# V of the first block projected first, four V staging tiles, and a new order on VectorE in an attention + feed-forward kernel

### What is the reference?

```python
Q = (x @ Wq.T).reshape(b, s, h, hd)          # x: [16, 2048, 1024], 16 heads of 64
K = (x @ Wk.T).reshape(b, s, h, hd)
V = (x @ Wv.T).reshape(b, s, h, hd)
scores = jnp.einsum('bshd,bstd->bsht', Q, K) / math.sqrt(hd)   # 16 x 16, within one token
attn = jax.nn.softmax(scores, axis=-1)
out = jnp.einsum('bsht,bstd->bshd', attn, V).reshape(b, s, dm) @ Wfc.T
x = _layernorm(x + out)
# feed-forward: gf from the mean over tokens of x, then three cycles of
#   tf = sigmoid(gelu(gelu(gelu(out@w1+b1)@w2+b2)@w3+b3)@w4+b4)
#   coupling = 0.1 + adaptive_range * (0.7*gf + 0.3*tf - 0.5) * 2
#   out = out + coupling * [p_r, -p_i, -o_r, o_i](out)
x = _layernorm(x + out)
```

### What does the change do?

- The 14 loads ahead of the slots come in the order x, wv, wq, wk. Block 0's V is projected first; each of its four stores is issued behind one load of wk, and its gathers behind the last load.
- Slots 0 to 15 project 40 chunks (V, Q, K of block 0, V and Q of block 1) where they projected 32 (without Q of block 1). In block 1 the eight slots that held Q and K hold one chunk of K each.
- Four staging tiles Vs for two, in room that attT gives up (2 tiles of attT for 4).
- VectorE: the normalisation comes before the residual; the second half of the residual and the statistics move to the next slot; x1_bf, the cast of the weighted sum and the sum over tokens (token_sum) are last. In two slots of four the cast of the weighted sum is done by ScalarE.
- GpSimd: rstd and the loads of x stand at other slots, three weight loads of the global net move from slot 128 to 132, and the coefficients take fewer steps with wider operands. The slots are 148.

```diff
+AV_ACT = (0, 1)
+R0 = [3] * 4 + [2] * 8 + [3] * 4
+NSLOT = 148
...
-            for ch in (2 * p, 2 * p + 1):
-                add_dense("QKVV"[ch // 8], ch // 24, ch % 8, t)
+            for ch in range(sum(R0[:p]), sum(R0[:p + 1])):
+                add_dense("VQKVQ"[ch // 8], ch // 24, ch % 8, t)
+        elif r == 1 and p in QKV_ORD:
+            if QKV_ORD[p] < 8:
+                add_dense("K", 1, QKV_ORD[p], t)
+            else:
+                add_dense("V", 2, 2 * QKV_ORD[p] - 16, t)
+                add_dense("V", 2, 2 * QKV_ORD[p] - 15, t)
...
-    Vs = [at("Vs%d" % i, 1024, BF16, 205056 + 2048 * i) for i in range(2)]
+    Vs = [at("Vs%d" % i, 1024, BF16, o) for i, o in enumerate((205056, 207104, 168192, 170240))]
...
-                if v >= 10:
-                    a.wait_ge(dVs[v % 2], 16 * (v // 2 - 2))
-                dst = Vp[v] if v < 8 else Vs[v % 2]
+                if v >= 8:
+                    a.wait_ge(dVs[v % 4], 16 * (b - 1))
+                dst = Vp[v] if v < 8 else Vs[v % 4]
... scalar_program, slot t
-            for i in d:
+            for i in d[:1]:
+                evict(i)
+            if 0 <= ut < NU and (t - LAG_FC) % 4 in AV_ACT:
+                evict_av(ut)
+            for i in d[1:]:
                 evict(i)
... vector_program, slot t
             if 0 <= u < NU:
                 negmax(u)
+            if 0 <= u - 1 < NU:
+                normalise(u - 1)
+            for i in late[1:]:
+                residual(i)
+            if late:
+                statistics(DENSE[late[0]][1])
             for i in fc[:1]:
                 residual(i)
-            if 0 <= u - 1 < NU:
-                normalise(u - 1)
-            if 0 <= ut < NU:
-                evict_av(ut)
-            for i in fc[1:]:
-                residual(i)
-            if fc:
-                statistics(DENSE[fc[0]][1])
-            jx = t - LAG_FC - 1
+            late = fc
+            jx = t - LAG_FC - 2
             if jx >= 0 and jx % 4 == 0 and jx // 4 < NT:
                 x1_bf(jx // 4)
-            if t - 1 in XSLOT:
+            if 0 <= ut < NU and (t - LAG_FC) % 4 not in AV_ACT:
+                evict_av(ut)
+            jr = t - LAG_FC - 7
+            if jr >= 0 and jr % 4 == 0 and jr // 4 < NT - 2:
+                token_sum(jr // 4)
+            if t - 1 in XSLOT and XSLOT[t - 1] >= NT - 2:
                 token_sum(XSLOT[t - 1])
... gpsimd_program
-            if t % 16 == 13 and t // 16 + 2 < NB:
-                load_x(t // 16 + 2)
+            if t % 16 == 0 and 2 <= t // 16 + 1 < NB:
+                load_x(t // 16 + 1)
...
+            jf = t - LAG_FC - 1
+            if jf >= 0 and jf % 4 == 0 and jf // 4 < NT:
+                rstd(jf // 4)
             if t == 128:
...
+            if t == 132:
                 g.dma_start(gw1[:, :], dgw1.ap()).then_inc(dW2, 16)
... sync_program
-                src = bass.AP((dwq, dwk, dwv)[(i - 2) // 4], (i - 2) % 4 * 256, [[8192, 128], [1024, 8], [1, 256]])
+                src = bass.AP((dwv, dwq, dwk)[(i - 2) // 4], (i - 2) % 4 * 256, [[8192, 128], [1024, 8], [1, 256]])
             s.dma_start(F0[i % 4][:, :], src).then_inc(dF[i % 4], 16)
+            if i >= 10:
+                store_v(i - 10)
+        gather_v(0)
         s.dma_start(pk[:, :], dpk.ap()).then_inc(dPK, 16)
...
-            if 9 <= t <= 16:
-                store_v(t - 9)
-            if t == 13:
-                gather_v(0)
-            if t == 17:
-                gather_v(1)
+            if 11 <= t <= 14:
+                store_v(t - 7)
...
-            if 2 <= b < NB and p == 0:
+            if 1 <= b < NB and p == 3:
                 gather_v(b)
```

More of the change, by code:

```diff
@@ L28 @@
 LAG_FC = 19
-XSLOT = {LAG_FC + 4 * j + (4 if j < NT - 2 else 2): j for j in range(NT)}
-NSLOT = 147
+XSLOT = {LAG_FC + 4 * j + (4 if j < NT - 2 else 3): j for j in range(NT)}
+AV_ACT = (0, 1)
+R0 = [3] * 4 + [2] * 8 + [3] * 4
+NSLOT = 148
 QKV_ORD = {0: 0, 1: 1, 2: 2, 4: 3, 5: 4, 6: 5, 8: 6, 9: 7, 10: 8, 12: 9, 13: 10, 14: 11}
@@ L130, in build_nc @@
     V2 = [at("V2%d" % i, 4160, BF16, 131072 + 8320 * i) for i in range(2)]
-    attT = at("attT", 4096, BF16, 164096)
+    attT = at("attT", 2048, BF16, 164096)
     Pe = [at("Pe%d" % i, 512, BF16, 172288 + 1024 * i) for i in range(2)]
@@ L233, in build_nc @@
     sTC, sGZ, dSZ, dOZ = sem("sTC"), sem("sGZ"), sems("dSZ", 4), sem("dOZ")
-    dXT, dQK, dVs, dVl = sems("dXT", 2), sems("dQK", 2), sems("dVs", 2), sems("dVl", 2)
+    dXT, dQK, dVs, dVl = sems("dXT", 2), sems("dQK", 2), sems("dVs", 4), sems("dVl", 2)
     dF, dWF, dVq = sems("dF", 4), sem("dWF"), sem("dVq")
@@ L318, in dense @@
             if a == 0 and kind in "QK" and c % 2 == 0:
-                te.wait_ge(sCV, (3 if kind == "Q" else 7) + c // 2)
+                te.wait_ge(sCV, (7 if kind == "Q" else 11) + c // 2)
             if a == 0 and kind == "V":
-                te.wait_ge(sCV, 12 + 2 * (c % 2))
+                te.wait_ge(sCV, 4 + 2 * (c % 2))
             out = DB[BANK[i]][:, :]
@@ L327, in dense @@
                 elif kind == "FC":
-                    l = attT[:, (a % 4) * 1024 + k * 128: (a % 4) * 1024 + k * 128 + 128]
+                    l = attT[:, (a % 2) * 1024 + k * 128: (a % 2) * 1024 + k * 128 + 128]
                     r = wfc[:, k * 1024 + c * 512: k * 1024 + c * 512 + 512]
@@ L436, in tensor_program @@
                 dense(i)
-            if t == NSLOT - 3:
+            if t == NSLOT - 4:
                 dense(N_ATT_DENSE)
@@ L546, in evict_pt, with evict_av @@
             a.activation(PT[u % 2][:, :], TBh[:, 0:512], AF.Copy).then_inc(sPT, 1)
+        def evict_av(u):
+            j = u // 4
+            a.wait_ge(sAV, u + 1)
+            if u % 4 == 0 and j >= 2:
+                a.wait_ge(sDN, IDX[("FC", j - 2, 1)] + 1)
+            a.activation(bass.AP(attT, (j % 2) * 1024 + (u % 4) * 32, [[2048, 64], [8, 4], [128, 8], [1, 8]]),
+                         bass.AP(AVB, 0, [[512, 64], [128, 4], [8, 8], [1, 8]]), AF.Copy).then_inc(sAVe, 1)
+            a.activation(bass.AP(attT, 64 * 2048 + (j % 2) * 1024 + (u % 4) * 32,
+                                 [[2048, 64], [8, 4], [128, 8], [1, 8]]),
+                         bass.AP(AVB, 64, [[512, 64], [128, 4], [8, 8], [1, 8]]), AF.Copy).then_inc(sAVo, 1)
         def evict_x1(j):
@@ L642, in scalar_program @@
                 evict_x1(XSLOT[t])
-            for i in d:
+            for i in d[:1]:
                 evict(i)
-            if t == NSLOT - 5:
+            if 0 <= ut < NU and (t - LAG_FC) % 4 in AV_ACT:
+                evict_av(ut)
+            for i in d[1:]:
+                evict(i)
+            if t == NSLOT - 6:
                 a.wait_ge(dPK, 16)
@@ L783, in evict_av @@
             v.wait_ge(sAV, u + 1)
-            if u % 4 == 0 and j >= 4:
-                v.wait_ge(sDN, IDX[("FC", j - 4, 1)] + 1)
-            v.tensor_copy(bass.AP(attT, (j % 4) * 1024 + (u % 4) * 32, [[4096, 64], [8, 4], [128, 8], [1, 8]]),
+            if u % 4 == 0 and j >= 2:
+                v.wait_ge(sDN, IDX[("FC", j - 2, 1)] + 1)
+            v.tensor_copy(bass.AP(attT, (j % 2) * 1024 + (u % 4) * 32, [[2048, 64], [8, 4], [128, 8], [1, 8]]),
                           bass.AP(AVB, 0, [[512, 64], [128, 4], [8, 8], [1, 8]])).then_inc(sAVe, 1)
-            v.tensor_copy(bass.AP(attT, 64 * 4096 + (j % 4) * 1024 + (u % 4) * 32,
-                                  [[4096, 64], [8, 4], [128, 8], [1, 8]]),
+            v.tensor_copy(bass.AP(attT, 64 * 2048 + (j % 2) * 1024 + (u % 4) * 32,
+                                  [[2048, 64], [8, 4], [128, 8], [1, 8]]),
                           bass.AP(AVB, 64, [[512, 64], [128, 4], [8, 8], [1, 8]])).then_inc(sAVo, 1)
@@ L896, in vector_program @@
             else:
-                w = (wq, wk, wv)[(i - 2) // 4]
+                w = (wv, wq, wk)[(i - 2) // 4]
                 v.tensor_copy(bass.AP(w, (i - 2) % 4 * 256, [[8192, 128], [1024, 8], [1, 256]]),
@@ L906, in vector_program @@
         v.tensor_scalar(cc[:, 3:4], pk[:, 22:23], 0.3, None, ALU.mult).then_inc(sCO, 1)
+        late = []
         for t in range(NSLOT):
@@ L991, in load_x @@
             if b == 2:
-                g.wait_ge(sDN, IDX[("V", 0, 7)] + 1)
+                g.wait_ge(sDN, IDX[("K", 0, 7)] + 1)
             if b >= 3:
@@ L1015, in agc, with two, both @@
                 return bass.AP(ag, 8 * n + o, [[NT * 2, 128], [2, 4]])
+            def two(i):
+                return bass.AP(ctmp, 4 * i, [[128, 128], [4, 2], [1, 4]])
+            def both(i):
+                return bass.AP(ctmp, 4 * i, [[128, 128], [0, 2], [1, 4]])
             g.wait_ge(sAG, 4 * n + 4)
@@ L1024, in coefficients @@
             g.tensor_tensor(w(4), w(2), agc(1), ALU.mult)
+            g.tensor_scalar(w(31), w(6), -1.0, None, ALU.mult)
             g.drain()
-            g.tensor_tensor(w(5), w(3), r, ALU.mult)
+            g.tensor_tensor(w(7), w(3), r, ALU.mult)
             g.drain()
-            g.tensor_scalar(w(10), w(5), 0.25, None, ALU.mult)
```

(59 more changed lines are left out.)

### What did one profiled run look like?

How to read it: one execution, slowest core, us unless ns; L and a number is a source line. 1 busy time by engine, 2 the same in 40 slices (tenths; PEclk the granted TensorE clock), 3 DMA queues, 4 the chain that set the end, 5 groups by cost and what they waited for, 6 DMA issues and landing times.

```text
span 1200.3 us, 22081 instructions; the slowest of 8 cores (1181.6 to 1200.3 us)
## 1 busy us (share of the span) xinstructions
PE 1043.0 (87%) x5936; PEld 512.7 (43%) x5936; DVE 746.9 (62%) x1359; ACT 733.0 (61%) x1938; POOL 164.1 (14%) x385
## 2 busy tenths in 40 slices
PE   2774998999999999899999769999999999999852
PEld 0332554555555555455554434444444444444320
DVE  1311676776777777667778664746666575747495
ACT  0222665656656666466666554758676767776755
POOL 0000000000000000000001001041505040405063
PEclk9977999999999999899999879999999999999976
DMA  9998876676876764756737422030515151422225
GB/s 216 266 159 117 147 159 112 162 158 135 177 142 151 172 132 98 148 134 151 163 102 171 120 74 62 1 89 5 152 43 153 38 140 59 118 72 71 71 106 193
DMA packets 212900, 148.24 MB, mean 123 GB/s; under 512 B 132759, under 2 KB 190359, under 8 KB 211102
## 3 DMA queue, kind: packets, MB, share of 16 engines
q1 hardware_dynamic: 210414, 132.25, 45.6%
q0 software_dynamic: 2368, 14.58, 6.7%
HBM read 94.23 MB, written 50.37 MB: 120 GB/s over the span
## 4 chain that ended last, share of the span: by engine, by line
PE 48%; DVE 17%; issue 15%; DMA 13%; ACT 4%; DVEq 1%; SPq 1%; POOL 0%; ACTq 0%; POOLq 0%
PE D L338 31%; DMA v_scr<-Vs 5%; PE S L360 5%; DVE tmp L843 3%; PE AV L360 2%; PE T L360 2%; DVE Z L860 2%; PE T L268 2%; PE AV L283 2%; DMA v_scr<-Vp 2%; DVE st L807 2%; DVE s L801 2%; DMA F<-wk 1%; DVE Pn L777 1%; DMA F<-xT 1%
## 5 line engine op out<-in xcount | busy, mean ns | idle before, releaser
L508 ACT ACTIVATE Pe<-S,nm 128x128 bf16<-128x128 f32 x512 | 182.4, 377 | 117.5 <-DVE nm L767 116.6
L338 PE MATMUL D<-xT,w 128*128 128x512 bf16 x768 | 186.9, 383 | 0.6
L338 PE MATMUL D<-xT,wq 128*128 128x512 bf16 x512 | 123.5, 387 | 23.8 <-DVE wq L898 23.8
L360 PE MATMUL S<-h,w 128*128 128x512 bf16 x384 | 116.7, 386 | 23.8 <-ACT h L572 23.6
L338 PE MATMUL D<-wv,xT 128*128 128x512 bf16 x512 | 124.4, 390 | 10.7 <-DVE wv L898 10.7
L338 PE MATMUL D<-wfc,attT 128*128 128x512 bf16 x512 | 130.3, 401 | 1.1 <-DVE attT L788 1.1
L767 DVE TENSOR_REDUCE nm<-S 128x4 f32<-128x512 f32 x128 | 88.2, 689 | 62.1 <-PE S L255 61.3
L338 PE MATMUL D<-xT,wk 128*128 128x512 bf16 x512 | 119.8, 378 | 3.5 <-DVE wk L898 3.5
L546 ACT ACTIVATE PT<-T 128x512 bf16<-128x512 bf16 x128 | 78.1, 610 | 60.6 <-PE T L268 60.3
L338 PEld LDWEIGHTS D<-xT,w 128*128 128x128 bf16 x768 | 74.7, 98 | 92.0 <-issue 6.4
L508 ACT ACTIVATION_READ_ACCUMULATOR Pe<-S,nm 128x1 f32 x512 | 109.9, 215 | 0.0
(11 more groups left out here) (138 smaller groups left out, 1739.3 us busy)
## 6 DMA issues: line engine op xcount, KB each, us to landing
xr<-xr SPq DMA_DIRECT2D x32, 512.0 KB, 6.0
s_scr<-s SPq DMA_DIRECT2D x32, 512.0 KB, 3.9
sL<-s_scr SPq DMA_DIRECT2D x28, 512.0 KB, 4.9
out<-oT SPq DMA_DIRECT2D x28, 384.0 KB, 4.3
QX<-Qs SPq DMA_DIRECT2D x32, 256.0 KB, 4.1
V<-v_scr SPq DMA_DIRECT2D x128, 64.0 KB
x_scr<-x1T SPq DMA_DIRECT2D x32, 256.0 KB, 5.5
xT<-x_scr SPq DMA_DIRECT2D x32, 256.0 KB, 4.4
```

What stands on the lines that cost most here:

```text
L338: mm = te.matmul(out, l, r, start=(k == 0), stop=(k == 7))
L360: mm = te.matmul(L2B[m][:, :], w2[:, k * 512 + m * 128: k * 512 + m * 128 + 128], h1[q % 2][:, k * 512:(k + 1) * 512], start=(k == 0), sto ...
L508: ins = a.activation(Pe[u % 2][:, g * 128:(g + 1) * 128], S[u % 2][:, g * 128:(g + 1) * 128], AF.Exp, bias=nm[:, j:j + 1], scale=1.0, accu ...
```

### How fast was the old version?

| what | before |
| --- | --- |
| time, median of 3 runs (lowest to highest) | 1202.13 us (1197.24 to 1212.41) |
| the profiled execution: its time; the span of its slowest core | 1201.87 us; 1200.3 us |
| spans of the 8 cores | 1181.6 to 1200.3 us |
| busy share of the span: TensorE, VectorE, ScalarE, GpSimd | 87%, 62%, 61%, 14% |
| mean share of the 16 DMA engines, 0 to 40 us, 40 to 80 us, 80 to 110 us | 0.92, 0.93, 0.95 |
| TensorE busy in 150 to 240 us, 240 to 330 us, 840 to 1020 us | 83.97 of 90, 84.77 of 90, 173.21 of 180 |
| exponentials of a slot on ScalarE | 4 x (377 + 215) ns |
| copy of the transposed softmax on ScalarE, once a slot | 610 ns |
| cast of the weighted sum on VectorE, twice a slot | 412 ns each |

### What was expected?

TensorE was taken to set the pace of the attention slots, with three kinds of stall on the path. 9 + 7 + 18 + 4 - 2 = 36 us off 1202 gave 1166 us, 8 times in 10 between 1143 and 1189 us.

### Did it help?

Faster: a run takes 4.8% less time than it did.

The changed kernel takes 1147.85 us (median of 4 runs) where the kernel before took 1203.70 us beside it: a ratio of 0.952, with an interval of 0.944 to 0.960. It is faster by 4.8%. One of the four runs, of 1195.63 us, had a lower granted clock on one die; medians count such runs, ratios leave them out. Its profiled execution took 1146.29 us, the spans of its cores lie between 1136.1 and 1144.5 us, and TensorE is busy for 89% of the slowest one (87% before), VectorE for 61%, ScalarE for 68% (61% before).

The account below looks back on a forecast made before the run.

Parts of the forecast that it names:

- V sent out early: Before the first weighted sum: TensorE's 17.6 us standstill for V's way through DRAM shrinks; 9 us of it kept as gain.
- Q of block 1 projected in the gap: Eight chunks of 1.74 us leave block 1's slots for the gap before the first weighted sum; 7 us kept as gain.
- four staging tiles: Waits on PT, 19.4 us in all, and the slow clock behind them mostly go with four tiles: 18 us gained.
- rstd ahead of the weight loads: On GpSimd: the longest wait for the normalised softmax, 5.7 us, goes when rstd moves ahead; 4 us gained.
- ScalarE's casts and the extra slot: ScalarE's share of the casts and the added slot together cost 2 us.
- The direction and the range: Faster by over 2% 0.74, within 2% 0.19, slower 0.07; 8 times in 10 between 1143 and 1189 us.
- the 18.05 us of four slots between stalls: Attention slots: TensorE sets the pace, and the 18.05 us are nearly all its work.
- K's weights come later: Among the weight loads: V goes first, bytes stay, so K's weights arrive later; only 9 of 17.6 us kept.
- The strongest way to a slower time: Where ScalarE takes casts it needs over 5 us, more than a slot: 1210 us in all; slower had chance 0.07.

### Why the time fell by 56 us, and where the forecast of 36 us went wrong

The attention stage runs as a pipeline of slots; two 128x512 chunks are projected in most of them, and every fourth holds the output projection (FC) of 128 tokens, which VectorE follows with a residual and the statistics of a layer norm. A slot is dated here by the start of its maximum over the scores on VectorE; the first comes in slot 12. The forecast was 1166 us, 36 us less than before, as the sum of 9 us for V sent out early, 7 for Q of block 1 projected in the gap, 18 for four staging tiles, 4 for rstd ahead of the weight loads, less 2 for ScalarE's casts and the extra slot. The kernel took 1147.85 us beside 1203.70. The direction and the range held, but that the sum came within 20 us is luck: 16 us were credited to a part that cost 16, and the largest gain, 26 us, stood nowhere in it.

**The main cause is VectorE's order, which the forecast left out.** It took the 18.05 us of four slots between stalls as nearly all TensorE's work. After the change they take 16.95 us, which over slots 32 to 128 is 26 us, nearly half of the gain. A busy TensorE hid it: over two such groups of four slots the traces have it busy for 35.17 of 36.10 us before and for 33.90 of 33.90 us after, with the same 241 matmuls. With the second half of the residual and the statistics alone put back into the slot of the output projection, four slots took 18.0 us and the kernel 1177.34 us, 29 more than the change (23 by the ratios to the kernel before, 0.971 and 0.952; 27 by the traces over slots 32 to 128, 433.9 against 406.9 us); with VectorE's whole old order it took 1178.54 us. The normalisation ahead of the residual did not shorten the slots by itself: it stayed first in the run with 1177.34 us (whether the gain needs it wasn't tried).

The cause is an order: VectorE did the residual of the projection's second chunk, which is there only at the end of the slot, and the statistics ahead of the next maximum, while the next unit's scores lay ready. The timeline of the kernel before shows it, start and duration in us:

```profile
594.09 0.39 PE L255 MATMUL S<-KX,QX 72*128 72x128 bf16 x4
...
595.00 0.69 DVE L801 TENSOR_TENSOR s<-D,xr 128x512 f32<-128x512 f32 x1
595.61 1.28 DVE L807 BATCH_NORM_STATS2 st<-s 128x6 f32<-128x512 f32 x2
...
597.15 0.69 DVE L767 TENSOR_REDUCE nm<-S 128x4 f32<-128x512 f32 x1
```

The maximum came 3.1 us after the scores began, 0.6 us in the kernel after. The chain of waits of the kernel before, from which the 18.05 us were read, showed it too: in these four slots it leaves TensorE from 231.9 to 238.4 us and runs over VectorE (start us, us, what).

```profile
234.61 0.69 DVE s L801
...
235.82 0.69 DVE st L807
...
237.71 0.70 DVE Pn L777
```

The Trainium skill, page "TensorE: Matmul & The Clock Gate", section "Architectural detail: the array is 16× 32×32, not 1× 128×128", says that VectorE and ScalarE take their instructions strictly in order; the traces agree, with the scores ready at 594.5 us and their maximum started at 597.15, behind the residual and the statistics.

**The first part cost 16 us where 9 + 7 = 16 were credited.** The first part is V of block 0 loaded, projected and sent out first, and Q of block 1 projected in slots 0 to 15. With the old loads, the old projections of slots 0 to 15 and Q of block 1 back in its place, and all the rest of the change kept, the kernel took 1131.75 us, 16 less than the change (19 by the ratios), and slot 32 came at 188.4 us in place of 204.1. Against that run both gains are there: slots 12 to 16, where V was waited for, took 24.9 us in place of 38.1, and slots 16 to 28, which Q of block 1 left, 40.9 in place of 50.4. The step that failed is the price: slot 12 came 38.5 us later (121.4 and 82.9 us). K, whose weights now come last, became the wait, 24.3 us of TensorE in one piece, after 8.1 us for the load of x of block 1, whose chunks of V now stand ahead of the first scores. The forecast had seen that K's weights come later, and priced it within the 9 us; it had not seen what else would start then. V's gathers, done at 95 us, release on GpSimd the loads of wfc and of x of block 2, and these run beside the four transfers of K, which took 23.1 us to land (4.2 before). With those two loads held back until K lay in place, and nothing else changed, K's transfers landed in 5.6 us, TensorE's wait for K fell to 11.1 us and the kernel took 1131.36 us, as much as without the first part. The Trainium skill, page "DMA: Bandwidth & Descriptors", section "Queues, rings and completion order", says that each DMA engine goes round between the queues that have work for it; 23.1 against 5.6 us with and without a full second queue agrees with a share of that kind.

**Four staging tiles: right, and of the right size.** 18 us were forecast. Over slots 32 to 128 the kernel before stood 18.6 us on top of its rhythm of 18.05 us, and after the change nothing; with two tiles put back the kernel took 1164.58 us, 17 us more (13 by the ratios, 14 to 21 by the cores' slots 28 to 136).

**The end of the slots: the mechanism likely, the size too small.** 4 us were forecast from TensorE's longest wait for the normalised softmax, 5.7 us, which was put down to rs, a factor of the layer norm that GpSimd makes (rstd), coming late behind weight loads; slots 128 to 136 took 10.4 us less (27.5 for 37.9). The trace before shows rs 5.2 us late, begun 17 us behind the issue of six weight loads on GpSimd; the trace after shows three loads issued together and a gap of 0.4 us. VectorE's order and the shared casts made little of it: with the whole old order these slots took 29.2 us, with all casts on VectorE 29.5. That GpSimd's order made the rest is argued from the traces and wasn't tested.

**ScalarE's casts cost nothing.** 2 us were taken off for them and the extra slot. With all casts back on VectorE the kernel took 1150.13 us, not faster than with them shared; the extra slot had no run of its own. The strongest way to a slower time, that ScalarE needs over a slot for its work, didn't come: eight slots of the kernel after, 526.2 to 560.2 us, hold 27.05 us of its work in 34.0 us.

The last 3.9 us, behind slot 136, have no run of their own.

### What carries over to other kernels?

A rhythm without listed stalls isn't yet the floor: compare it with the longest engine's plain work (for these four slots 16.95 us, the length of a stretch of the chain after that holds TensorE's matmuls alone) before calling it bound, see whether the chain of waits leaves that engine once in each round, and look for an instruction that waits in order for the end of its own slot while the next slot's work lies ready; putting it behind the next slot's first steps gave 26 us here for no work saved. When a wait is to be removed by sending one transfer earlier, ask which transfer takes its place as the last one, and which large loads its completion will release beside that one. A change of several parts should be undone part by part even when it wins: here one part cost 16 us; one added wait, which holds two loads back, won them again, but no more than leaving the part out did.

### What was not expected of the hardware?

A short transfer can wait long for full engines: four transfers of 128 KB took 23.1 us to land beside 2 MB and 1 MB loads from the other queue, 5.6 us without them, and the issuing instruction of one of the six transfers of K alone lasted 15.4 us on its queue (the others 0.9 to 2.5 us). TensorE's granted clock was at half, its lower level of 1.2 GHz, from 102 to 120 us, after it had stood still since 96.4 us.
